# An attention and feed-forward block on eight cores: four reorderings around the third step of the software pipeline

## The edit

In step 1 the maxima of the cross-attention scores stand behind score blocks 4 to 7 instead of 3 to 6 (T counts from 0), their turn behind block 8 instead of 7, and the query and key blocks of the next input stand at T = 9 and g = 0 to 3 instead of T = 7, 8 and g = 1 to 3. For steps 1 and 2 the transposes of the next normalised input, which stood at the end of the step before, now stand behind the second score block (T = 1), on TensorE and on ScalarE. At the end of step 0 VectorE makes the low parts of the cross queries before it copies the values instead of after. The diff is complete.

```diff
--- before.py
+++ after.py
@@ -211,7 +211,11 @@
 
         QK_SELF, QK_CROSS = {7: 0, 8: 1}, {1: 2, 2: 3, 3: 4}
 
-        MAX2_AT_1 = {3: (0, 1), 4: (2, 3), 5: (4, 5), 6: (6, 7)}
+        MAX2_AT_1 = {4: (0, 1), 5: (2, 3), 6: (4, 5), 7: (6, 7)}
+        QK_SELF_1, QK_CROSS_1 = {9: 0}, {0: 1, 1: 2, 2: 3, 3: 4}
+
+        def mt2_at(i):
+            return 8 if i == 1 else MT2_AT
 
         def max2_at(i):
             return MAX2_AT_1 if i == 1 else MAX2_AT
@@ -238,7 +242,9 @@
 
         TAIL_REC, TAIL_PROJ = 4, 6
 
-        def qk_at(on):
+        def qk_at(on, i):
+            if i == 1:
+                return QK_SELF_1, QK_CROSS_1
             return (QK_SELF, QK_CROSS) if CROSS in on else (QK_FIRST, {})
 
         def units_of(on):
@@ -909,10 +915,12 @@
 
                 on, tab = streams_of(i), ring(streams_of(i), before_of(i))
                 for T in range(NT):
-                    if T == MT2_AT and CROSS in on:
+                    if T == mt2_at(i) and CROSS in on:
                         max_row(1, i - 1, ps_f2[1])
                     if SELF in on and T:
                         exps1(T, i, tab["st", T][0])
+                    if i in (1, 2) and T == 1:
+                        tr_hi_part(0, i + 1, ps_t0)
                 for g in range(NG):
                     if CROSS in on:
                         exps2(g, i - 1, tab["st2", g][0], on)
@@ -961,7 +969,6 @@
                 q2_hi_part(0, 2)
                 load_table(ACT.Exp, exp_table, 1)
                 exps1(0, 1, tab["st", 0][0])
-                tr_hi_part(0, 2, ps_t0)
 
             def step_third():
 
@@ -980,7 +987,6 @@
                 max_row(0, 2, flat[tab["mt", 0][0]])
                 load_table(ACT.Exp, exp_table, 2)
                 exps1(0, 2, tab["st", 0][0])
-                tr_hi_part(0, 3, ps_t0)
 
             def step(i):
 
@@ -1420,6 +1426,10 @@
                 for T in range(NT):
                     if SELF in on and T:
                         scores1(T, i, take(tab, ("st", T), i))
+                    if i in (1, 2) and T == 1:
+                        if i == 2:
+                            pe.wait_ge(resid[1].sem, resid[1].at(0))
+                        normalised_input(i - 1)
                     if CROSS in on:
                         if T in FILL_MAX2 and FFN in before_of(i) and SELF in on:
                             unread(FILL_MAX2[T], take_pv(0, 0, i, on, bank_of))
@@ -1427,10 +1437,10 @@
                             maxima2(u, i - 1, on, ps_f2)
                     if i == 0 and T == 2:
                         bias_w1_columns()
-                    if T == MT2_AT and CROSS in on:
+                    if T == mt2_at(i) and CROSS in on:
                         max_turn(1, i - 1, ps_f2[1])
-                    if T in qk_at(on)[0] and QKV in on:
-                        qk(qk_at(on)[0][T], i + 1, on)
+                    if T in qk_at(on, i)[0] and QKV in on:
+                        qk(qk_at(on, i)[0][T], i + 1, on)
                     if SELF in on and T == ctx_at(i):
                         ctx_turn(i, take_pv(0, 1, i, on, bank_of))
                     if SELF in on and T % 2 and T > 1:
@@ -1443,8 +1453,8 @@
                         scores2(g, i - 1, take(tab, ("st2", g), i))
                     if g == 0 and SELF in on:
                         values1(NG - 1, i, take_pv(0, NG - 1, i, on, bank_of))
-                    if g in qk_at(on)[1] and QKV in on:
-                        qk(qk_at(on)[1][g], i + 1, on)
+                    if g in qk_at(on, i)[1] and QKV in on:
+                        qk(qk_at(on, i)[1][g], i + 1, on)
                     if g == TR3_AT and FFN in on and SELF in on:
                         transposes(2, i - 2, flat[take(tab, ("tr", 2), i)])
                     if g >= 1 and CROSS in on:
@@ -1542,7 +1552,6 @@
                 q2_block(1, 0, 2)
                 q2_block(2, 0, 2)
                 scores1(0, 1, take(tab, ("st", 0), 0))
-                normalised_input(0)
 
             def step_third():
 
@@ -1573,8 +1582,6 @@
                 max_turn(0, 2, flat[take(tab, ("mt", 0), 1)])
                 values(2, take(tab, ("v", 0), 1))
                 scores1(0, 2, take(tab, ("st", 0), 1))
-                pe.wait_ge(resid[1].sem, resid[1].at(0))
-                normalised_input(1)
 
             def step(i):
 
@@ -2116,8 +2123,8 @@
                             reduce2(u, i - 1, ps_f2)
                     if QKV in on and CROSS in on and T == 1 and i <= 2:
                         tr_lo_part(0, i + 1, ps_t0)
-                    if T in qk_at(on)[0] and QKV in on:
-                        qk_parts(qk_at(on)[0][T], i + 1)
+                    if T in qk_at(on, i)[0] and QKV in on:
+                        qk_parts(qk_at(on, i)[0][T], i + 1)
                     if SELF in on and T == ctx_at(i):
                         ct_parts(i, pv_bank(0, 1))
                     if SELF in on and T % 2 and T > 1:
@@ -2133,8 +2140,8 @@
                 for g in range(NG):
                     if g == TR3_AT + 1 and FFN in on and SELF in on:
                         tr_lo_part(2, i - 2, flat[tab["tr", 2][0]])
-                    if g in qk_at(on)[1] and QKV in on:
-                        qk_parts(qk_at(on)[1][g], i + 1)
+                    if g in qk_at(on, i)[1] and QKV in on:
+                        qk_parts(qk_at(on, i)[1][g], i + 1)
                     if g >= 1 and CROSS in on:
                         out_copy(1, g - 1, i - 1, pv_bank(1, g - 1))
                     if g == RECIPROCAL_AT and SELF in on:
@@ -2218,8 +2225,8 @@
                 maxima(7, 8, 9)
                 layer_norm(0, 2)
                 normalise(0, 2, 0)
+                q2_lo_part(0, 2)
                 copy_values(1, 3)
-                q2_lo_part(0, 2)
 
             def step_third():
 
```

## What the kernel has to compute

```python
h1 = ln(x, n1_g, n1_b)                       # x: (8 inputs per core, 256 tokens, 320 features), f32
x  = attn(h1, h1, q1, k1, v1, o1_w, o1_b, 20 heads) + x      # self-attention, head size 16
h2 = ln(x, n2_g, n2_b)
x  = attn(h2, context, q2, k2, v2, o2_w, o2_b, 20 heads) + x # cross-attention, context (77, 192)
h3 = ln(x, n3_g, n3_b)
a, g = split(h3 @ ff_w1 + ff_b1, 2)          # 320 -> 2 * 1280
out  = a * gelu(g) @ ff_w2 + ff_b2 + x
# attn: softmax(q k^T / 4) v per head, then @ wo + bo; ln: eps 1e-5
```

## Where the time went without the edit

| what | value |
|---|---|
| time, median | 673.54 us |
| time of the profiled execution | 673.37 us |
| span of its slowest core | 671.8 us (cores 666.1 to 671.8) |
| TensorE busy | 592.6 us, 88% |
| VectorE, ScalarE, GpSimd busy | 67%, 47%, 27% |
| chain that ended last | TensorE 64%, VectorE 19%, issue 9%, ScalarE 4%, DMA 2% |
| third step (`attention(1)` and what follows) | about 118 to 182 us of the span |
| TensorE, 122 to 124 us | busy 0.22 of 2 us, granted clock 0.50 |
| TensorE, 134 to 136 us | busy 2.00 of 2 us, granted clock 1.00 |

### Profiler output for the unedited kernel

One profiled execution on the slowest core, in us unless ns is written; L12 is line 12 of the kernel. 1 busy time (PEld: TensorE's weight loads), 2 busy tenths in 40 slices (PEclk: granted clock), 3 DMA queues, 4 the chain that ended last, 5 costly groups with the idle time before them and its releaser, 6 DMA issues.

```text
span 671.8 us, 17478 instructions; the slowest of 8 cores (666.1 to 671.8 us)
## 1 busy us (share of the span) xinstructions
PE 592.6 (88%) x5964; PEld 419.3 (62%) x5964; DVE 450.8 (67%) x969; ACT 315.8 (47%) x473; POOL 182.9 (27%) x188
## 2 busy tenths in 40 slices
PE   4857975695789999999999999999999998999997
PEld 4623533353446776677657775677567846886886
DVE  3898868468777775778577757776777666644421
ACT  0236545454465237633663356434752385346332
POOL 5054046004421313141223113222313131323332
PEclk9957877596889999999999999999999999999999
DMA  8950030133104111411123111301041102011000
GB/s 239 334 179 6 33 82 21 35 76 84 49 9 110 31 30 47 97 43 31 47 68 72 32 45 28 94 21 38 21 111 30 36 22 61 1 33 46 1 20 21
DMA packets 36901, 40.02 MB, mean 60 GB/s; under 512 B 10584, under 2 KB 31616, under 8 KB 36432
## 3 DMA queue, kind: packets, MB, share of 16 engines
q1 hardware_dynamic: 34800, 29.73, 16.7%
q10 hardware_dynamic: 2016, 9.18, 4.3%
HBM read 16.50 MB, written 2.62 MB: 28 GB/s over the span
## 4 chain that ended last, share of the span: by engine, by line
PE 64%; DVE 19%; issue 9%; ACT 4%; DMA 2%; DVEq 1%; POOL 1%; SPq 0%; ACTq 0%; POOLq 0%
PE ps L1152 35%; PE ps L1408 9%; PE ps L1299 5%; DVE m_q L2038 5%; PE ps L1311 3%; PE ps L1145 3%; PE ps L1217 2%; PE ps L1260 2%; ACT probs L870 2%; PE ps L1271 2%; DMA probs<-in_v 2%; DVE o_c L2070 1%; DVE m_q L2047 1%; DVE xhat L1951 1%; PE ps L1241 1%
## 5 line engine op out<-in xcount | busy, mean ns | idle before, releaser
L1152 PE MATMUL ps<-ah,w 128*128 128x256 f16 x960 | 153.2, 273 | 1.4 <-DVE ah L1963 0.7
L624 POOL TENSOR_TENSOR ff_l<-ff_g,ff_h 128x256 fp32r<-128x256 f32 x80 | 58.7, 734 | 245.6 <-ACT ff_h L906 245.4
L1152 PEld LDWEIGHTS ps<-ah,w 128*128 128x128 f16 x960 | 93.8, 98 | 21.8 <-issue 9.8
L870 ACT ACTIVATE probs<-ps,sc 128x1024 f32<-128x1024 f32 x80 | 85.7, 1110 | 42.8 <-PE ps L1260 42.6
L2038 DVE TENSOR_REDUCE m_q<-ps 128x4 f32<-128x1024 f32 x80 | 95.5, 1217 | 12.7 <-PE ps L1217 11.7
L1152 PE MATMUL ps<-al,w 128*128 128x256 f16 x320 | 87.2, 272 | 0.0
L906 ACT ACTIVATE ff_h<-ff_g 128x256 fp32r<-128x256 f32 x80 | 33.3, 416 | 99.1 <-DVE ff_g L2089 99.1
L896 ACT ACTIVATE ff_g<-ps,cvec,sc 128x256 f32<-128x256 f32 x80 | 45.0, 563 | 73.2 <-PE ps L1152 70.1
L2089 DVE SCALAR_TENSOR_TENSOR ff_g<-ps,cvec,ff_g 128x256 f32<-128x256 f32 x80 | 38.5, 481 | 59.1 <-ACT ff_g L896 56.4
L1408 PE MATMUL ps<-w_h,ff_h 128*128 128x320 f32 x160 | 55.4, 346 | 1.6 <-POOL ff_l L624 1.5
L879 ACT ACTIVATE probs<-ps,sc 77x1024 f32<-77x1024 f32 x40 | 44.1, 1110 | 18.3 <-PE ps L1271 18.1
(11 more groups left out here) (198 smaller groups left out, 1235.0 us busy)
## 6 DMA issues: line engine op xcount, KB each, us to landing
w<-in_w ACTq DMA_DIRECT2D x3, 1152.0 KB, 20.6
o_c<-o_raw SPq DMA_DIRECT2D x16, 192.0 KB, 3.6
x_in<-in_x SPq DMA_DIRECT2D x8, 320.0 KB, 3.1
xb<-in_x SPq DMA_DIRECT2D x8, 320.0 KB, 2.9
out<-late SPq DMA_DIRECT2D x8, 320.0 KB, 2.2
q<-qk_h SPq DMA_DIRECT2D x16, 128.0 KB, 2.6
k<-qk_h SPq DMA_DIRECT2D x16, 128.0 KB, 2.1
o_c<-o_raw SPq DMA_DIRECT2D x16, 128.0 KB, 3.6
```

The source lines that it names most:

```text
L624: nc.gpsimd.tensor_tensor(ff_l[:, m % 2], ff_g[:, m % 2], ff_h[:, m % 2].bitcast(f32), ALU.subtract).then_inc(ffl_done.sem, 1)
L870: nc.scalar.activation(probs[:, T % NP, :], flat[s][:, :], ACT.Exp, scale=sc[:, E1:E1 + 1]).then_inc(exp_done[0].sem, 1)
L1152: last = mm(dst, lhs, rhs, start=(n == 0), stop=(n == len(pairs) - 1))
```

## On the chip

The kernel needs nearly the same time, 0.47% more.

The changed kernel takes 676.87 us (median) where the kernel before takes 674.03 us in the same comparison: ratio 1.0047, 95% interval 1.0031 to 1.0062. The changed kernel is slower by about 3 us, clear of the noise and far inside 2%. The time lies just above the forecast range (670.5 to 676.5 us).

The account below looks back on a forecast made before the run. TensorE was taken as the bound from the third step's context wait to the end of the attention. The terms -0.6 +0.66 +0.5 +0.7 made about +1 us, partly absorbed: 674.0 us forecast, range 670.5 to 676.5 us.

Parts of the forecast that it names:

- The expected gain that would not come: Third step, TensorE and ScalarE waits of 2.67 and 5.66 us: looks worth 3 to 4 us, most expected not to come.
- Low parts of the queries 0.6 us earlier: Third step: low parts, no longer behind the value copies, come about 0.6 us earlier, and the context with them; counted -0.6.
- About nothing is left on TensorE: Third step: first maxima (0.66 us) now run behind the context wait, against 0.6 us earlier arrival; about nothing left on TensorE.
- 0.66 us of moved maxima: Third step, TensorE: first cross maxima must run behind the context wait instead of ahead of the context's turn; counted +0.66.
- the clock only as a chance of a gain: Third step: filled gap might keep the clock up for part of the following 10 us; then 3 to 4 us won, 670 us.
- 0.5 us for the later turn of the maxima: Third step: turn one block later leaves less work to hide its row's DMA before the cross scores; estimated 0.5 us lost.
- 0.7 us in the fourth step: ScalarE's copy of the transposes comes behind 1.11 us of exponential; low parts and reductions start about 0.7 us later.
- The four terms: Low parts -0.6, moved first maxima +0.66, later turn of the maxima +0.5, fourth step +0.7: about +1 us.
- partly absorbed: Forecast sum: the about +1 us was taken as partly absorbed, giving no change that counts, 674.0 us.

## Review

### Why the prediction was wrong

The forecast was no change that counts, 674.0 us with a range to 676.5 us; measured were 676.87 us, a ratio of 1.0047 (1.0031 to 1.0062).

**Main cause.** In the third step the change takes the first cross maxima out from behind the DMAs of the cross queries, but the next thing that TensorE does there is the turn of the context, whose load stands behind the same six DMAs in SyncE's queue. On the slowest cores TensorE waits 3.65 us for the context where it waited 2.67 us for the queries; the turn of the context comes no earlier (8.01 us after the exponential's table load, 8.00 before), and what stood ahead of it now stands behind it. From that turn to the first normalisation of the attention output a core takes 28.00 us instead of 24.83 us, 11.5 us of it at half clock instead of 5.7 us: about 1.6 us of this is the order, the rest comes with the clock. With the move of the maxima, their turn and the query blocks alone the kernel took 677.78 us against 673.88 us. With the context's load issued ahead of the query DMAs and everything else as changed it took 673.92 us against 673.88 us. The loss is then gone, though the order still costs its 1.6 us and the fourth step half a microsecond: the turn of the context comes 2.1 us earlier (5.92 us after the table load), the half clock is shorter with it, and that pays for both.

**The expected gain that would not come: right.** That the 2.67 us wait would turn into a wait for the context was forecast from the issue at 122.32 us and a DMA of 1.89 us; the trace after shows it (3.65 us, released by the context's DMA, itself 2.02 us long and on the chain that ended last). That the context landed hardly before its turn ran was read rightly too: in the kernel before TensorE still waited 0.13 us for it there. Loading the context early in the kernel before is worth nothing (ratio 1.0003, 0.9989 to 1.0017), as the queries end last there.

**Low parts of the queries 0.6 us earlier: the term was too large.** They start 0.21 us after the table load instead of 0.47 us (means of eight cores), and the first of SyncE's six query issues follows after 1.63 us instead of 1.90 us. But on four cores of the execution after one of the six issues took 1.1 to 1.3 us instead of 0.6 us, and the context is issued 5.79 us after the table load in both kernels (means). The 0.6 us are those of the slowest core alone, on which the low parts started 0.75 us after the table load; on two cores they started after 0.2 us already before the change. The term was worth 0 in these two executions, and 0.3 us on the cores without a long issue. No run moved the low parts by themselves.

**"About nothing is left on TensorE": the step that failed.** The forecast weighed 0.66 us of moved maxima against 0.6 us of earlier arrival and had the clock only as a chance of a gain. This stretch grew by 3.2 us. Cores with the same amount of half clock in it show what the order takes: 24.4 us before and 26.0 us after with some 4 us at half clock, 25.6 us and 27.2 us with some 9 us, so 1.6 us either way. In the first pair TensorE is busy 0.7 us longer, for the 12 products of the first maxima that now stand in the stretch, and idle 0.9 us longer: 0.4 us of it for VectorE's reductions of the maxima and 0.2 us for the DMA of their row. The products were sized rightly, then; nothing came in to pay for them, and the waits that the new order brings were left out but for the row. The other 1.5 us or so come with the clock: 5.8 us more at half clock, some 0.3 us for each us of it. Filling TensorE's gaps with products that nothing reads took 8.5 us of half clock and 2.5 us of time out of the stretch, which is 0.3 us as well. The part of the clock moves from one execution to the next: with the context loaded early in the kernel before, at the same kernel time, the stretch had 8.0 us of half clock and took 25.39 us, and against that it grew by 2.6 us.

The Trainium skill's page "TensorE: Matmul & The Clock Gate", section "HAM oscillation — how this bites in real kernels", describes DMA waits after which the array's clock is found at half rate, and puts the cost at half of the throttled time. With the gaps filled the trace agrees on the first: on each of the three cores on which the clock fell, it fell 1.7 to 2.0 us after the end of a wait of 2.6 to 3.1 us for the context. In the changed kernel it fell on the slowest core at 118.1 us, when the wait for the context had only begun, and behind a wait of 2.84 us for VectorE's copy of the values. On the cost the trace shows 0.3 rather than 0.5 us for each us at half clock, and the measurement decides: in the kernel before, a core with 9.3 us of half clock in the stretch had TensorE busy 1.8 us longer than a core with 4.1 us, and idle 0.6 us less.

**0.5 us for the later turn of the maxima: too large.** The cross scores waited 0.26 us for the row of the maxima on the slowest core.

**0.7 us in the fourth step: right.** The copy of the transposes stands behind an exponential more; TensorE waits 2.21 us for the reductions behind it instead of 0.3 to 0.5 us. The reductions start 6.9 us after the exponential's table load on every core before, and 7.4 to 7.5 us after it on five cores of the changed kernel; on the other three it is 7.9 to 8.6 us, and with them the stage is 0.84 us longer in the mean (9.41 to 10.25 us). With the transposes alone moved the kernel took 675.19 us against 673.88 us, ratio 1.0016 (1.0003 to 1.0030), and this stage 10.01 us.

**The sum and the range: too low and too narrow upwards.** The four terms made about +1 us, and only half of that went into the forecast ("partly absorbed") without a word on what absorbs it; behind the fourth step the cores took 0.5 us less, and nothing else gave anything back. A stretch whose length depends on where the clock falls had its spread in the trace before: 6.8 to 13.7 us of half clock over the eight cores, 32.1 to 33.9 us for the same work. The slowest core sets the time, so one core with a long half clock is enough to set it.

### What to carry to other kernels

Before an instruction is moved from behind a wait, read what its engine runs next and which queue feeds that: if it is the same queue, the wait only changes its name, and its place in the queue has to move with it. Work that ran while a load was still under way cost nothing there; put behind the load, it is paid, here with 0.7 us of products and 0.9 us of idle time, and more where the engine runs at half clock. The price of an order can be told from that of the clock by comparing cores that spent the same time at half clock. For a kernel on eight cores take the spread of the cores, not one core, for the range: the time follows the slowest.

### What the runs showed of the hardware

The half clock of TensorE differed from core to core in the same execution of the same program. With products that nothing reads in TensorE's gaps it lasted 0 us on five cores and 6.8, 6.8 and 10.2 us on three, between the exponential's table load and the first normalisation, which took 32.9 to 33.5 us on the five and 35.2 to 35.8 us on the three. On core 5, one of the three, TensorE was busy 0.20 of the 2 us from 122 to 124 us at full clock, and was found at half clock from 126 to 128 us, when it was busy 1.63 of 2 us: the fall hits the work that comes behind the gap. Without the filling products all eight cores fell to half clock there, before the change as after it. A DMA issue on SyncE's queue took 0.6 us in most cases, and 1.1 to 1.3 us once on each of four cores in the execution after; six in a row put off the small load behind them by 3.9 us.
